# Mix work inside the attention spread over more steps and partly moved to GpSimd, with weight loads asked for one step ahead

### What does this kernel compute?

```python
x = L0_attn_x                                   # (4, 512, 256) f32
x = x + attn(layernorm(x))
x = x + ffn(layernorm(x))

def attn(x):                                    # H = 16 heads, each of two halves of HD = 8
    q = (x @ Wq).reshape(b, t, 2 * H, HD).transpose(0, 2, 1, 3) * scaling
    k = (x @ Wk).reshape(b, t, 2 * H, HD).transpose(0, 2, 1, 3)
    v = (x @ Wv).reshape(b, t, H, 2 * HD).transpose(0, 2, 1, 3)
    aw = softmax(einsum('bhqd,bhkd->bhqk', q, k) + causal)
    aw = aw.reshape(b, H, 2, t, t)
    aw = aw[:, :, 0] - lam * aw[:, :, 1]
    a = einsum('bhqk,bhkd->bhqd', aw, v)
    a = a * rsqrt(mean(a * a, axis=-1, keepdims=True) + 1e-05) * (1.0 - LAMBDA_INIT)
    return a.transpose(0, 2, 1, 3).reshape(b, t, H * 2 * HD) @ Wo

def ffn(x):                                     # 16 experts, top 2 of the best 2 of 4 groups
    scores = sigmoid(x @ router_weight.T)
    routed = sum over the chosen experts of weight * (relu2(x @ w_up[e]) @ w_down[e])
    return routed + relu2(x @ shared_up) @ shared_down
```

### What does the change do?

Squares of the heads move from one ScalarE operation for a batch to one GpSimd product a step, and their sums to two VectorE reductions in two steps. The heads are kept in row order and normed in place, two of four row tiles on GpSimd and two on VectorE. The scale factors of heads and of rows (`newton`) and two of four row norms of batches 0 and 1 go to GpSimd, the rest is spread over more stages. Each batch's logits come two stages later, in the second unit of a step. Weights are loaded one step ahead, and steps that hold the last sums, the variance or the first row norms take no weight block (`LIGHT`).

```diff
-        SQUARE, MEAN, NORM = mix_at(0), mix_at(1), mix_at(2)
+        FIRST_SUMS, LAST_SUMS, NORM = mix_at(0), mix_at(1), mix_at(2)
         HEADS = (mix_at(2), mix_at(3))
         PROJECT = (mix_at(4, False), mix_at(5, False))
-        VAR, SCALE = mix_at(6, False), mix_at(7, False)
-        ROWS_AT = (mix_at(7, False), mix_at(8, False))
-        LOGITS = mix_at(9, False)
+        ADDED = (mix_at(5, False), mix_at(6, False))
+        VAR, ROWS = mix_at(7, False), mix_at(8, False)
+        ROWS_AT = (mix_at(8, False), mix_at(9, False))
+        LOGITS = mix_at(11, False)
+        LIGHT = [i for i in range(STEPS) if i not in LAST_SUMS and i not in VAR and i != min(ROWS)]
+        WEIGHTS_AT = {i: n for n, i in enumerate(LIGHT[:NX])}
...
-def square(act, D, K, flat, b):
-    act.activation(flat, K.attn[:, b, 0:D.TB * D.E], ACT.Square).then_inc(K.squared, 1)
+def square_group(pool, D, K, i):
+    b, g = i // D.G, i % D.G
+    if g == 0 and b:
+        pool.wait_ge(K.mean_ready, b)
+    heads = heads_group(D, K, b, g)
+    pool.tensor_tensor(heads_group(D, K, D.B - 1, g), heads, heads, ALU.mult).then_inc(K.squared, 1)
...
+def norm_row(eng, D, K, b, t):
+    eng.wait_ge(K.scales_ready, b + 1)
+    eng.wait_ge(K.heads_turned, D.KC * (b + 1))
+    out, row = rows_of(D, K, b)[:, t, 0:D.E], entry(K.x_sb, b * D.TB + t)
+    shift, rstd = K.shift[:, t:t + 1], K.rstd[:, t:t + 1]
+    if t < 2 or b >= D.B - 2:
+        eng.activation(out, row, ACT.Identity, bias=shift, scale=rstd).then_inc(K.rows_normed, 1)
+    else:
+        eng.tensor_scalar(out, row, rstd, shift, ALU.mult, ALU.add).then_inc(K.rows_normed, 1)
...
+def sum_squares(dve, D, K, flat, b, half):
+    n = D.G // 2
+    dve.wait_ge(K.squared, D.G * b + n * (half + 1) if b < D.B - 1 else D.G * b + 1)
+    heads = slice(half * n * 2, (half + 1) * n * 2)
+    dve.tensor_reduce(K.mean_sq[:, :].rearrange("p (t h) -> p t h", t=D.TB)[:, :, heads],
+                      squares(D, flat)[:, :, heads], AX.X, ALU.add).then_inc(K.half_summed, 1)
...
+def newton(eng, link, out, root, var, factor):
+    link(eng.tensor_tensor(out, root, root, ALU.mult))
+    link(eng.tensor_tensor(out, out, var, ALU.mult))
+    link(eng.tensor_scalar(out, out, -0.5 * factor, 1.5 * factor, ALU.mult, ALU.add))
+    return eng.tensor_tensor(out, out, root, ALU.mult)
...
+def norm_head(eng, D, K, b, t):
+    eng.wait_ge(K.head_scaled, b + 1)
+    n = D.E // D.VD
+    scale = K.head_rstd[:, t * n:(t + 1) * n]
+    heads = heads_of(D, K, b)[:, t].rearrange("p (h d) -> p h d", d=D.VD)
+    eng.tensor_tensor(heads, heads, scale.unsqueeze(2).to_broadcast([P, n, D.VD]), ALU.mult
+                      ).then_inc(K.heads_normed, 1)
...
 # SyncE
+            load_weights(WEIGHTS_AT[0])
...
-                if i < NX:
-                    load_weights(i)
+                if i + 1 in WEIGHTS_AT:
+                    load_weights(WEIGHTS_AT[i + 1])
...
 # GpSimd, end of step i
-                if i < NX:
-                    split_low(i)
-                if i == NX + 2:
+                if i in WEIGHTS_AT:
+                    split_low(WEIGHTS_AT[i])
+                if 2 <= i < 2 + G * FIRST:
+                    pool.wait_ge(M.mixed, i - 1)
+                    square_group(pool, D, K, i - 2)
+                if i in LAST_SUMS:
+                    head_scale(pool, D, K, pool_steps, LAST_SUMS[i])
+                    for t in range(2):
+                        norm_head(pool, D, K, LAST_SUMS[i], t)
+                if i in VAR:
+                    row_scales(pool, D, K, pool_steps, VAR[i])
+                    for t in range(2, TB):
+                        norm_row(pool, D, K, VAR[i], t)
+                if i == 2 + G * FIRST + 2:
                     routing_constants(pool, D, K)
...
 # ScalarE
-                if i in SCALE:
-                    norm_rows(act, D, K, SCALE[i])
+                if i in ROWS:
+                    norm_row(act, D, K, ROWS[i], 0)
                 exp(i, 2)
...
                 exp(i, 3)
-                if i in SQUARE:
-                    act.wait_ge(M.mixed, i - 1)
-                    square(act, D, K, work_of(SQUARE[i]), SQUARE[i])
-                if i in VAR:
-                    row_root(act, D, K, VAR[i])
+                if i in ROWS:
+                    norm_row(act, D, K, ROWS[i], 1)
                 exp(i, 4)
...
 # VectorE
-                if i in VAR:
-                    row_scales(dve, D, K, steps, VAR[i])
...
 # TensorE
-                if i in LOGITS:
-                    pe.wait_ge(M.acc_stored, i)
-                    logits(pe, D, K, turned, LOGITS[i])
...
+                    if n == 1 and i in LOGITS:
+                        pe.wait_ge(M.acc_stored, i - 1)
+                        pe.wait_ge(K.aTl_ready, KC * HEADS[0][i - 1] + 1)
+                        logits(pe, D, K, turned, LOGITS[i])
```

More of the change, by code:

```diff
@@ L313, in norm @@
                 dve.wait_ge(M.dve_step, LN_STEPS * b + TB)
-                stand(dve, M.passed)
+                stand(dve, K.passed)
                 for t in range(TB):
@@ L427, in heads_of, with heads_group @@
 def heads_of(D, K, b):
-    return K.attn[:, b, 0:D.TB * D.E].rearrange("p (g w) -> p g w", g=D.G)
+    return K.attn[:, b, 0:D.TB * D.E].rearrange("p (t e) -> p t e", e=D.E)
+def heads_group(D, K, b, g):
+    n = D.E // D.G
+    return heads_of(D, K, b)[:, :, g * n:(g + 1) * n]
 def rows_of(D, K, b):
@@ L437, in squares @@
 def squares(D, flat):
-    return flat.rearrange("p (h d) -> p h d", d=D.VD)
-def normed(D, K):
-    return K.work[:, :].rearrange("p (t e) -> p t e", e=D.E)
+    return flat.rearrange("p (t h d) -> p t h d", t=D.TB, d=D.VD)
 def plain_T(D, K, c):
@@ L454, in rows_T, with square_last @@
     return (K.q_ring, K.k_ring)[low][:, (1, 2, 0, 1)[b], c, :]
-def square(act, D, K, flat, b):
-    act.activation(flat, K.attn[:, b, 0:D.TB * D.E], ACT.Square).then_inc(K.squared, 1)
+def square_last(act, D, K):
+    act.activation(K.work[:, :], K.attn[:, D.B - 1, 0:D.TB * D.E], ACT.Square).then_inc(K.squared, 1)
+def square_group(pool, D, K, i):
[4 more added lines that the diff above has]
+    pool.tensor_tensor(heads_group(D, K, D.B - 1, g), heads, heads, ALU.mult).then_inc(K.squared, 1)
 def head_root(act, D, K, b):
@@ new lines, in mean_square, with head_scale @@
+def mean_square(dve, D, K, b):
+    dve.wait_ge(K.half_summed, 2 * b + 2)
+    dve.tensor_scalar(K.head_var[:, :], K.mean_sq[:, :], 1.0 / D.VD, EPS, ALU.mult, ALU.add).then_inc(K.mean_ready, 1)
+def newton(eng, link, out, root, var, factor):
[3 more added lines that the diff above has]
+    return eng.tensor_tensor(out, out, root, ALU.mult)
+def head_scale(eng, D, K, link, b):
+    eng.wait_ge(K.head_rooted, 2 * b + 2)
+    newton(eng, link, K.head_rstd[:, :], K.head_root[:, :], K.head_var[:, :], 1.0 - LAMBDA_INIT
+           ).then_inc(K.head_scaled, 1)
@@ L567, in add_rows, with row_stats @@
     dve.tensor_tensor(rows, rows, ps, ALU.add).then_inc(K.rows_added, 1)
-def row_stats(dve, D, K, link, b, pair):
-    dve.wait_ge(K.rows_added, 2 * b + pair + 1)
+def row_stats(dve, D, K, link, b, t):
+    dve.wait_ge(K.rows_added, 2 * b + t // 2 + 1)
     stand(dve, K.passed)
-    for t in range(2 * pair, 2 * pair + 2):
-        dve.bn_stats(K.stats[:, t, :], entry(K.x_sb, b * D.TB + t)).then_inc(K.dve_step, 1)
-        link.count[0] += 1
+    dve.bn_stats(K.stats[:, t, :], entry(K.x_sb, b * D.TB + t)).then_inc(K.dve_step, 1)
+    link.count[0] += 1
 def row_var(dve, D, K, link, b):
     dve.wait_ge(K.dve_step, link.base + link.count[0])
+    if b:
+        dve.wait_ge(K.scales_ready, b)
     stand(dve, K.passed)
@@ L587, in row_var, with row_scales @@
     dve.tensor_scalar(K.var[:, :], K.mv[:, :, 1], EPS, None, ALU.add).then_inc(K.var_ready, 1)
-def row_scales(dve, D, K, link, b):
-    dve.wait_ge(K.rooted, 2 * b + 2)
+def row_scales(eng, D, K, link, b):
+    eng.wait_ge(K.rooted, 2 * b + 2)
     if b:
[L594 to L597, removed]
+        eng.wait_ge(K.rows_normed, D.TB * b)
+    link(newton(eng, link, K.rstd[:, :], K.root[:, :], K.var[:, :], 1.0))
+    link(eng.tensor_tensor(K.shift[:, :], K.mv[:, :, 0], K.rstd[:, :], ALU.mult))
+    eng.tensor_scalar(K.shift[:, :], K.shift[:, :], -1.0, None, ALU.mult).then_inc(K.scales_ready, 1)
 def turn(pe, D, K, rows, ps, c):
@@ L878, in wait_piece @@
                     pe.wait_ge(K.plain_copied, KC * ROWS_AT[c][i] + c + 1)
-            if i in LOGITS:
-                pe.wait_ge(K.logits_exped, LOGITS[i] + 1)
+            if i + 1 in LOGITS:
+                pe.wait_ge(K.logits_exped, LOGITS[i + 1] + 1)
         def unit_at(i, n):
@@ L1001, in mix @@
                     pool.wait_ge(M.mixed, i)
+                if i == G * FIRST:
+                    pool.wait_ge(K.half_summed, 2 * FIRST - 1)
+                if i == G * FIRST + G // 2:
+                    pool.wait_ge(K.half_summed, 2 * FIRST)
                 odd = M.recip[:, i % 2].rearrange("p t h two -> p (t h) two")[:, :, 1]
@@ L1012, in mix @@
```

(89 more changed lines are left out.)

28 lines of the change are left out of this document (8 added, 20 removed).

### What does the profiler show before the change?

How to read it: one execution, slowest core, us unless ns; L and a number is a source line. 1 busy time by engine, 2 the same in 40 slices (tenths; PEclk the granted TensorE clock), 3 DMA queues, 4 the chain that set the end, 5 groups by cost and what they waited for, 6 DMA issues and landing times. The chain is left out here.

```text
span 589.1 us, 11166 instructions
## 1 busy us (share of the span) xinstructions
PE 484.7 (82%) x3886; PEld 312.4 (53%) x3887; DVE 381.4 (65%) x712; ACT 313.5 (53%) x492; POOL 262.2 (44%) x464
## 2 busy tenths in 40 slices
PE   1998998999889998889989998974993778899800
PEld 1886443444435443445534544553882778889700
DVE  3774977578797886978888763079569323444415
ACT  3454066567776776857668464763462414645500
POOL 8000036456664755545644343410666201666640
PEclk9999569579996997989989687787897887998955
DMA  6078556446533644333423100000222412542129
GB/s 215 24 264 208 194 147 191 163 125 200 156 115 110 170 138 130 105 99 98 120 73 109 35 25 1 1 2 1 82 91 81 144 37 82 182 162 94 50 90 338
DMA packets 62245, 68.53 MB, mean 116 GB/s; under 512 B 7644, under 2 KB 47858, under 8 KB 62193
## 3 DMA queue, kind: packets, MB, share of 16 engines
q1 hardware_dynamic: 56736, 58.34, 33.2%
q0 software_dynamic: 3792, 8.43, 4.1%
q10 hardware_dynamic: 1664, 1.07, 0.6%
HBM read 35.74 MB, written 33.50 MB: 118 GB/s over the span
## 5 line engine op out<-in xcount | busy, mean ns | idle before, releaser
L1046 ACT ACTIVATE attend_probs<-ps_slot 128x1024 f32<-128x1024 f32 x160 | 163.4, 1023 | 92.1 <-PE ps_slot L1210 91.4
L968 POOL TENSOR_SCALAR_AFFINE_SELECT attend_probs<-attend_probs 128x512 f32<-128x512 f32 x128 | 80.0, 639 | 125.2 <-ACT attend_probs L1046 125.0
L1232 PE MATMUL ps_slot<-k_ring,q_ring 24*128 24x384 f32 (+3 forms) x512 | 92.1, 421 | 13.3 <-ACT attend_probs L1046 11.2
L1272 PE MATMUL attend_ps_pv<-attend_probs,v_ring 128*17 128x512 f32 (+3 forms) x1024 | 101.8, 499 | 0.0
L1119 DVE TENSOR_REDUCE attend_neg_max<-ps_slot 128x2 f32<-128x1024 f32 x64 | 77.7, 1221 | 37.1 <-PE ps_slot L1246 37.0
L1210 PE MATMUL ps_slot<-q_ring,k_ring 26*128 26x384 f32 (+3 forms) x512 | 89.5, 410 | 8.2 <-DVE attend_neg_max L1119 3.5
L1210 PEld LDWEIGHTS ps_slot<-q_ring,k_ring 26*128 26x128 f32 x512 | 45.7, 207 | 79.0 <-issue 34.5
L1125 DVE TENSOR_REDUCE attend_neg_max<-ps_slot 128x2 f32<-128x768 f32 x64 | 60.0, 937 | 16.3 <-PE ps_slot L1246 16.2
L1246 PE MATMUL ps_slot<-mask_b,ident_b 128*128 128x256 bf16 (+1 forms) x320 | 63.1, 284 | 0.0
L1232 PEld LDWEIGHTS ps_slot<-k_ring,q_ring 24*128 24x128 f32 x512 | 47.1, 213 | 22.2 <-ACT attend_probs L1046 17.0
L1514 POOL DMA_INDIRECT routed_rows<-work,experts_row_dest x24 | 23.7, 987 | 49.8 <-ACT work L1569 44.0
(11 more groups left out here) (281 smaller groups left out, 1061.3 us busy)
## 6 DMA issues: line engine op xcount, KB each, us to landing
q_ring<-q_halves SPq DMA_DIRECT2D x64, 96.0 KB
k_ring<-k_halves SPq DMA_DIRECT2D x64, 96.0 KB
sorted_rows<-zeros_b SPq DMA_DIRECT2D x15, 387.0 KB, 4.1
experts_rows<-sorted_rows SPq DMA_DIRECT2D x11, 516.0 KB, 3.8
q_halves<-ffn_h SPq DMA_DIRECT2D x8, 512.0 KB, 4.0
k_halves<-ffn_h SPq DMA_DIRECT2D x8, 512.0 KB, 4.9
values<-v_stage SPq DMA_DIRECT2D x4, 544.0 KB, 5.9
v_ring<-values SPq DMA_DIRECT2D x32, 68.0 KB, 2.5
```

Source lines behind the costliest of these rows:

```text
L968: pool.affine_select(out=view, in_=view, pattern=[[0, SH], [1, P]], compare_op=ALU.is_ge, fill=0.0, base=0, channel_multiplier=-1).then_in ...
L1046: act.activation(M.probs[:, unit_at(i, n)], slot("s", i, n)[:, :, :], ACT.Exp).then_inc(M.exp_done, 1)
L1232: pe.matmul(ps[:, b, col:col + (tile + 1) * P], ring_rows(K.q_ring, i, b, g, rows, tile * P, P), ring_rows(K.k_ring, i, b, g, rows, 0, (ti ...
L1272: ins = pe.matmul(M.ps_pv[0][32 * s:32 * s + VW, kb * P:T], K.v_ring[:, i % VRING, kb, g, :], M.probs[:, unit_at(i, n), b, col:col + T - k ...
```

### How fast was the old version?

| what | value |
|---|---|
| median of 3 runs | 589.85 us (589.8 to 591.01) |
| profiled execution | 590.88 us, span 589.1 us |
| PE busy | 484.7 us, 82% |
| DVE busy | 381.4 us, 65% |
| ACT busy | 313.5 us, 53% |
| POOL busy | 262.2 us, 44% |
| mean granted clock of PE | 0.855 |

### What was expected?

TensorE was taken to limit the attention twice, by bubbles and by the lower clock behind them, losing about 25 us; half of that coming back gives about 578 us, range 567 to 590 us.

### Did it help?

New time over old: 0.9616, so faster.

The kernel after takes 565.48 us (median of 4 runs, 564.51 to 567.69) against 590.43 us for the kernel before on the same chip (four runs now): a ratio of 0.9616, 95% interval 0.9567 to 0.9666, so 25 us or 3.8% faster. Every ratio leaves out the runs over 1.5% above the fastest of their kernel and compares with the kernel before on the same chip, so a median of all runs, where one is given, need not fit its ratio. The profiled execution took 564.51 us, its span is 562.8 us.

A forecast was written before the change was run, and what follows sets the result against it.

The forecast's parts named there:

- The direction and the mechanism: Attention: faster by over 0.2% (chance 0.79); a TensorE bubble of about 2 us is paid again at a lower granted clock.
- the size of the pool: Whole attention: TensorE's loss to bubbles and the slow clock behind them, estimated at about 25 us.
- the half: Attention: half of the 25 us lost comes back, for a time of about 578 us.
- The four windows that were read: Attention slices of 10 us: two from 100 us lose some 7 us, from 170 about 3, from 220 about 2.7.
- Weights a step ahead: Attention: asking for weights a step ahead takes away the 2.3 us for which ScalarE sits on a DMA before its copy.
- The move to GpSimd: Attention: head scaling, row scaling and half of the norming leave VectorE and ScalarE for GpSimd, busy 5 to 6 of 10 us.
- It fits beside the cuts: GpSimd's extra 0.41 us multiply in 24 steps, and some 3 us in scaling and norming steps, stay off the path.
- The logits: Attention: logits moved to a later step's second unit take away TensorE's 2.0 us wait for the stored sums.
- The third batch's late steps: End of the attention: these steps are hardly changed, so not all bubbles go.

### Why was the prediction right, and too small?

**What it was.** The change closes bubbles of TensorE (gaps in which it waits for another engine) in the attention, and with each bubble goes a stretch at the lower clock. From the first to the last copy of an attention output the kernel takes 271.0 us where it took 298.7; TensorE idles 7.6 us less and is busy 20.2 us less with the same 2528 matmuls, at a mean granted clock of 0.95 in place of 0.87. That a bubble causes the lower clock was shown by making one: 2.4 us of extra copies on ScalarE in an undisturbed step left TensorE idle for 1.98 us, the granted clock then fell from 1.00 to 0.50 (1.2 GHz of 2.4), and two steps lost 4.6 us. The Trainium skill, "TensorE: Matmul & The Clock Gate", Part 1, says that the clock gate has two settings, half and full; the windows inside stretches agree, with 0.50 and 1.00.

**The direction and the mechanism** (a bubble is paid twice) were right. The time of 565.48 us lies 1.5 us under the range of 567 to 590 (the ratio applied to the 589.85 us that stood before gives 567.2), and the gain is twice the 12 us that was expected.

**The step that failed is the size of the pool.** The prediction put TensorE's loss in the whole attention at about 25 us and took half of it as coming back. 27.7 us came back, more than the whole pool, and leaving out most of two batches' logits gave 6.0 more, of which only 2.7 are the left-out matmuls' own time, so at least 31 us were lost. By the prediction's own count it was about 50 us (an estimate): at 102 matmuls in 10 us the 2528 matmuls of the attention would take 248 of its 298.7 us. The trace's clock gives as much: 275.1 us busy at a mean granted clock of 0.87 is some 36 us more than at the full clock, if the matmuls' time goes with the clock, and of the 23.6 us idle some 14 are beyond the 0.3 us that an undisturbed step shows. So the half was about right, and the pool was about twice what was counted.

The four windows that were read held 12.7 us of loss, and 25 is about twice that. They left out whole slow steps (a step's length is the time between ScalarE's copies of two successive attention outputs, 7.7 us undisturbed): steps 24, 26 and 27 took 11.73, 13.02 and 11.50 us and now take 8.19, 8.54 and 8.28. And 10 us windows split a bubble and its slow stretch between two rows: the window from 170 us was read as a loss of 3 us, but the two steps there fell by 5.7 us (10.42 and 11.54 to 7.97 and 8.27); the one from 220 us as 2.7, and its step fell by 5.0 (13.15 to 8.16). Lengths of steps would have shown both.

**Weights a step ahead** were priced by their 2.3 us wait and the matmul counts behind it at some 7 us. Done alone they shorten the three steps behind the first wait by 8.3 us and the attention by 12.9 us in the one trace taken; by the times the whole kernel gains 9 us (5 to 13), with runs scattered from 574 to 589 us. Whether they are the largest single part is not settled.

**The move to GpSimd** was right for the heads: with scaling and norms back on VectorE and ScalarE, all else as in the new kernel, the attention is 7.7 us longer, 5.6 of it in steps that scale and norm heads and 1.0 in the two that norm rows. It was not what empties the two steps of the rows' variance: those stay at 8.15 us (13.15 and 11.73 before). There the stages do it, together with the weights: with the weights back in every step and asked for late as well, these two steps stay short in the one trace taken, but the loss moves into steps behind them (the first and third behind the one of the first batch take 11.98 and 10.94 us, 8.28 and 8.27 before). The squares' move to GpSimd shows no gain of its own: the step in which ScalarE squared the first batch took 7.69 us before and after. Why the old stages were slow shows in step 16 of the kernel before: VectorE scaled the rows ahead of its next reductions and ScalarE then normed all four row tiles in one block, and TensorE waited for each in turn. TensorE first, then ScalarE, from the timeline of the kernel before:

```profile
224.30 0.44 PE L1210 MATMUL ps_slot<-q_ring,k_ring 26*128 26x384 f32 x2 [0.98 <-DVE attend_neg_max L1119]
...
226.90 0.79 PE L1232 MATMUL ps_slot<-k_ring,q_ring 24*128 24x384 f32 x4 [0.97 <-ACT attend_probs L1046]
...
223.87 2.08 ACT L489 ACTIVATE attn<-v_stage,shift,rstd 128x256 f32<-128x256 f32 x4
```

In the new stages scaling and norming lie in two steps, and the norms stand between different exponentials. Which of the two moves counts for more was not tried.

**"It fits beside the cuts"** holds only because weight blocks stay out of those steps, which the prediction did not price. The new operations were sized rightly: 0.40 us for a product (0.41 forecast), and about 2.6 and 2.3 us (3 forecast) in the steps where GpSimd scales and norms heads and rows. But with blocks in every step the high and low halves of the maxima, which GpSimd makes for TensorE, come up to 1.43 us late, TensorE waits 3.4 us for them in place of 0.2, and the attention is 4.5 us longer.

**The logits** gave next to nothing by their move. The prediction counted TensorE's 2.0 us wait for the stored sums as taken away. In the kernel before the logits shared a step with the next batch's head scaling, which VectorE did from 248.45 to 251.12 us, ahead of the copy of the sums at 251.16 that TensorE waited for:

```profile
251.65 1.96 PE L644 MATMUL attend_ps_turn<-rw_T,work 128*128 128x16 f32 x16 [1.98 <-DVE attend_sums_pv L1134]
```

That wait went, with the head scaling on GpSimd as well as the logits elsewhere, but 1.96 us of 16-column matmuls and a 0.98 us wait for ScalarE opened the same bubble two steps later: the steps that held logits and those that now hold them took 21.5 us (13.17 and 8.28) and take 21.5 (8.54 and 12.95) for the first batch, and 21.0 and 20.3 for the second.

**The third batch's late steps** were left alone as said: the longest step takes 14.43 us (14.40 before).

The parts do not add up to the gain. Weights ahead 12.9, GpSimd 7.7, weights kept out of the full steps 4.5 and the variance's steps some 8.5 make about 34 us against the 27.7 measured. Some of it is counted twice (step 16 shortened by 1.4 us with the weights ahead alone, and by 5.0 in all), and the steps that now hold the logits took back 8.4 us, which none of the parts counts. How much the stages are worth alone stays open: with the other parts undone the runs went from 575 to 595 us.

### What carries over to other kernels?

Where the granted clock moves with the load, price a bubble of the bottleneck engine by the length of the steps it spoils, not by the wait: here waits of 2.0 and 2.3 us cost 4.6 and 8.3 us. Look first for the engine that comes late at a fixed place (a copy that waits for its load, a reduction behind side work), and when its side work moves to another engine, empty the receiving steps of other work too. A wait that is moved without being shortened opens the same bubble elsewhere.

### What did the runs show of the hardware?

Small VectorE operations took longer while GpSimd was at work. In the kernel before, the last of four 64-element operations took 1.18 us; VectorE first, then GpSimd, in the same stretch:

```profile
170.46 0.54 DVE L532 TENSOR_TENSOR head_rstd<-head_rstd,head_var 128x64 f32<-128x64 f32 x1
171.03 0.62 DVE L533 SCALAR_TENSOR_TENSOR head_rstd<-head_rstd,head_root 128x64 f32<-128x64 f32 x1
171.69 1.18 DVE L534 TENSOR_SCALAR head_rstd<-head_rstd 128x64 f32<-128x64 f32 x1
...
169.66 1.92 POOL L968 TENSOR_SCALAR_AFFINE_SELECT attend_probs<-attend_probs 128x512 f32<-128x512 f32 x3 [1.84 <-ACT attend_probs L1046]
171.55 1.28 POOL L963 TENSOR_TENSOR ffn_l<-attend_weights,ffn_h 128x512 fp32r<-128x512 f32 x1
```

It ends at 172.87, just behind GpSimd's subtraction for a weight block, which ends at 172.83. The second batch's took 1.17 us, again beside such a subtraction. For the third batch, whose step holds no weight block, the same operation of the same kernel took 0.19 us:

```profile
326.50 0.19 DVE L534 TENSOR_SCALAR head_rstd<-head_rstd 128x64 f32<-128x64 f32 x1
```

In the kernel after the same kind of operation takes 0.24 us on GpSimd, and 0.20 us on VectorE for the last batch. The Trainium skill, "SBUF — State Buffer", "Who interferes with whom", says that the port pair that VectorE shares with GpSimd is an exclusive lock: for a VectorE operation in a two-port mode, which `tensor_scalar` can enter, whoever issues first has the pair for the whole instruction and the other fully blocks. The 1.18 us, behind a subtraction that started 0.14 us earlier, agrees with it.

The same bubble is not always paid twice. Step 25 of two of the kernels with scaling and norms back on VectorE and ScalarE has the same work and the same two waits of TensorE, 0.18 and 0.96 us; with the weights ahead the clock stayed at 1.00 and the step took 9.24 us, with the weights in step it fell and the step took 10.75 us (columns as in the earlier trace rows):

```profile
297.28:306.52 9.24, 8.10 (x87) 4.03 (x91) 8.15 (x13) 7.88 (x12) 4.77 (x12) 1.00 0.36 100
```

```profile
316.37:327.12 10.75, 9.61 (x87) 4.38 (x91) 8.31 (x13) 7.98 (x12) 4.71 (x12) 0.84 0.39 105
```

So a step's length in one trace can be off by 1.5 us for a bubble of this size.

The kernels whose weights come in step, or a step ahead in every step of the old order, vary from run to run far more (575 to 595 us and 574 to 589 us, in 11 and 10 runs) than the kernel after (564.5 to 567.7 us, in 4). Bubbles that are paid twice in some executions only would do that, but no run shows that this is the cause.
